# Routing order, batched one-hots and an early normalisation in a two-layer mixture-of-experts block

### What does this kernel compute?

```python
x = x + tanh(g_xattn[0]) * L0_xattn(layernorm(x), ctx)        # fp8-quantised product
x = x + tanh(g_ffn[0])   * L0_ffn(layernorm(x), ...)          # hidden 341
x = x + tanh(g_xattn[1]) * L1_xattn(layernorm(x), ctx, ctx)   # 8 heads of 32 channels
x = x + tanh(g_ffn[1])   * L1_ffn(layernorm(x), ...)          # hidden 224

# L0_ffn: 8 experts, top 2, gates scaled to sum 1 and applied to the experts' outputs
shared = silu(x @ sw1.T) * (x @ sw3.T) @ sw2.T
top_p, top_i = top_k(softmax(x @ wr.T), 2)
out = shared + sum over the 2 experts of gate * (silu(x @ ew1.T) * (x @ ew3.T)) @ ew2.T

# L1_ffn: as above, but chosen by score + bias, and the gate multiplies the expert's input
scores = softmax(x @ gate_w); sel = top_k(scores + bias, 2)
routed_in = x[token] * score
out = shared + scatter_add((silu(routed_in @ w1) * (routed_in @ w3)) @ w2)
```

### What does the change do?

Six edits. (1) In layer one, TensorE's inversion matmuls stand behind the next tile's up-product instead of ahead of it. (2) The sixteen one-hot operations per layer become two, one per choice, and in layer one the pair number moves from `where` to `what` as in layer two. (3) GpSimd splits the gates ahead of all gathers, and VectorE's `split_to_slots` moves from ahead of the last shared `hidden` to behind it. (4) At the attention's start two tiles are normalised ahead of `maximum(0)` and `maximum(1)`, the other two and the preparation of tile 4 behind them. (5) The statistics of tiles 0 to 3 are finished, and these tiles normalised, between the last steps of the attention on VectorE; TensorE turns them and ScalarE copies them ahead of the last tiles' square root. (6) TensorE's dummy transposes ahead of layer two's mixture stand between the pairs now, 8 and 8 instead of 8 and 16. One `hidden` and one `add_shared` move by one wait.

```diff
@@ -251,7 +250,7 @@
         x_final, out_stored = sem("x_final"), sem("out_stored")
 
         L = [Layer(0, A["h0"], sem, W0, xnd[0], yd[0], tg[:, 2:3], False, 4, 0, 2,
-                   (10, 15, 22), (23,)),
+                   (10, 15, 21), (24,)),
              Layer(1, A["h1"], sem, W1, xnd[1], yd[1], tg[:, 3:4], True, 6, 1, 4,
                    (9, 12, 16, 24, 27), (23, 26, 30))]
         w_dram = [A["w0"], A["w1"]]
...
@@ -410,13 +408,11 @@
             def dispatch(l):
 
                 store_rows(l)
+                if l.gated_input:
+                    split_gates(l)
                 pool.wait_ge(l.slots_ready, 2)
                 pool.wait_ge(l.rows_stored, 32)
-                for t in range(l.early, l.early + 2):
-                    gather(l, t)
-                if l.gated_input:
-                    split_gates(l)
-                for t in range(l.early + 2, l.early + AHEAD):
+                for t in range(l.early, l.early + AHEAD):
                     gather(l, t)
 
             def routed(l):
...
@@ -459,9 +455,11 @@
             act.wait_ge(gates_in, 2 * 16)
             s.activation(tg[:, :], gates[:, :], ACT.Tanh).then_inc(tg_ready, 1)
 
-            def square_root(n, after, tiles=slice(0, NT)):
+            def square_root(n, after, tiles=slice(0, NT), meanwhile=None):
 
                 s.preload_act_table(ACT.Sqrt)
+                if meanwhile:
+                    meanwhile()
                 act.wait_ge(var_ready, n)
                 s.activation(small[:, ROOT, tiles], small[:, VAR, tiles], ACT.Sqrt).then_inc(sqrt_ready, 1)
                 if after is not None:
...
@@ -512,12 +510,22 @@
                 weigh_first(i)
 
             def mixture(l):
-                square_root(2 + 2 * l.n, ACT.Exp)
-
-                for j in range(4):
+                def copy_pair(j):
                     act.wait_ge(l.xT_all, j + 1)
                     s.activation(xT[:, :, 2 * j * P:2 * (j + 1) * P], ps[j][:, :].rearrange("p (k t) -> p k t", k=KB),
                                  ACT.Copy).then_inc(l.xT_copied, 1)
+
+                def first_pairs():
+                    copy_pair(0)
+                    copy_pair(1)
+
+                if l.n:
+                    square_root(4, ACT.Exp, slice(4, NT), first_pairs)
+                else:
+                    square_root(2, ACT.Exp)
+                    first_pairs()
+                copy_pair(2)
+                copy_pair(3)
 
                 def fill_routed(t):
                     act.wait_ge(l.up_done, t - 1)
...
@@ -694,8 +702,15 @@
                                       xn[:, 2 * j + i, k * P:(k + 1) * P], ident[:, :])
                     last.then_inc(l.xT_all, 1)
 
-                for j in range(4):
-                    transpose_pair(j)
+                transpose_pair(0)
+                transpose_pair(1)
+                if l.n:
+                    pe.wait_ge(attn_added, NT)
+                    stay_busy(8, 3)
+                    pe.wait_ge(var_ready, 4)
+                    stay_busy(8, 3)
+                transpose_pair(2)
+                transpose_pair(3)
 
                 pe.wait_ge(l.xT_copied, 4)
                 pe.wait_ge(wr_in, 2 * 16)
...
@@ -768,9 +783,9 @@
 
                     pe.wait_ge(l.parts_ready, 1)
                     for m in range(TOPK * NT):
-                        pe.wait_ge(l.place_onehot, m + 1)
-                        last = mm(ps[6][:, 3 * P:3 * P + ROUTED], where[:, m, :],
-                                  what[:, m, :] if l.gated_input else in_tile[:, m, :],
+                        if m % NT == 0:
+                            pe.wait_ge(l.place_onehot, m // NT + 1)
+                        last = mm(ps[6][:, 3 * P:3 * P + ROUTED], where[:, m, :], what[:, m, :],
                                   start=(m == 0), stop=(m == TOPK * NT - 1))
                     last.then_inc(l.slot_psum, 1)
 
...
@@ -821,11 +836,13 @@
                         up(t + 1, after_t)
                         return
                     before_t, after_t = weights(t - 1), weights(t + 1)
-                    if t == l.invert_at:
+                    if t == l.invert_at and l.gated_input:
                         invert()
                     if t + 2 > l.early:
                         transpose_x(t + 2)
                     up(t + 1, after_t)
+                    if t == l.invert_at and not l.gated_input:
+                        invert()
                     if t == l.rank_at:
                         rank_pairs()
                     transpose_h(t)
...
@@ -938,10 +955,6 @@
             spread(NT - 1)
             values(NT - 1)
 
-            pe.wait_ge(attn_added, NT)
-            stay_busy(8)
-            pe.wait_ge(var_ready, 4)
-            stay_busy(16)
 
             mixture(L[1])
 
...
@@ -1239,22 +1252,17 @@
                 mark(v.scalar_tensor_tensor(place_of, tiles_of, float(-P), pos, ALU.mult, ALU.add))
                 last = tt(in_tile, tile_no.unsqueeze(1).to_broadcast([P, TOPK * NT, ROUTED]),
                           tiles_of.unsqueeze(2).to_broadcast([P, TOPK * NT, ROUTED]), ALU.is_equal)
-                if l.gated_input:
-                    mark(last)
-                    rest()
-                    last = tt(what, in_tile, pair_no[:, :].unsqueeze(2).to_broadcast([P, TOPK * NT, ROUTED]), ALU.mult)
-                last.then_inc(l.parts_ready, 1)
+                mark(last)
+                rest()
+                tt(what, in_tile, pair_no[:, :].unsqueeze(2).to_broadcast([P, TOPK * NT, ROUTED]), ALU.mult
+                   ).then_inc(l.parts_ready, 1)
                 between()
                 settle()
-                for m in range(TOPK * NT):
-                    if l.gated_input:
-                        last = v.tensor_scalar(where[:, m, :], place_no[:, :], place_of[:, m:m + 1], None, ALU.is_equal)
-                    else:
-                        last = v.tensor_scalar(where[:, m, :], place_no[:, :], place_of[:, m:m + 1], pair_f[:, m:m + 1],
-                                               ALU.is_equal, ALU.mult)
-                    last.then_inc(l.place_onehot, 1)
-                    if m % NT == NT - 1:
-                        between()
+                for k in range(TOPK):
+                    m = slice(k * NT, (k + 1) * NT)
+                    tt(where[:, m, :], place_no[:, :].unsqueeze(1).to_broadcast([P, NT, P]),
+                       place_of[:, m].unsqueeze(2).to_broadcast([P, NT, P]), ALU.is_equal).then_inc(l.place_onehot, 1)
+                    between()
                 mark(tt(cmp[:, :, :], row(9).unsqueeze(1).to_broadcast([P, ROUTED, E]),
                         tile_no.unsqueeze(2).to_broadcast([P, ROUTED, E]), ALU.is_le))
                 if l.gated_input:
...
@@ -1317,8 +1325,12 @@
 
             def mixture(l):
                 H = l.hidden
-                rstd(1.0, 2 + 2 * l.n)
-                normalise(2 + 3 * l.n, row_of, l.normed)
+                if l.n:
+                    rstd(1.0, 4, slice(4, NT))
+                    normalise(6, row_of, l.normed, range(4, NT))
+                else:
+                    rstd(1.0, 2)
+                    normalise(2, row_of, l.normed)
 
                 def hidden(t):
                     dve.wait_ge(l.silu_done, t + 1)
...
@@ -1365,8 +1377,6 @@
 
                 choose(l, between)
                 place(l, between)
-                if l.gated_input:
-                    split_to_slots(l)
 
                 def step(t):
 
...
@@ -1388,6 +1398,7 @@
                     for i in range(max(len(l.add_at), t - 2 if t > len(l.hidden_at) else 0), t - 1):
                         add_shared(i)
                 if l.gated_input:
+                    split_to_slots(l)
                     slot_gates(l)
                     dve.wait_ge(l.slot_gates, 1)
                 else:
...
@@ -1461,8 +1472,8 @@
                 prepare(0)
                 add_late(L[0], 1)
                 prepare(1)
+                prepare(2)
                 late_product(L[0], 3)
-                prepare(2)
                 add_late(L[0], 2)
                 prepare(3)
             else:
...
@@ -1473,20 +1484,20 @@
                 for i in range(4):
                     prepare(i)
             rstd(1.0 / CH, 3, slice(0, 4))
-            normalise(3, row_of, q_normed, range(4))
+            normalise(3, row_of, q_normed, range(2))
             add_late(L[0], L[0].late - 1)
+            maximum(0)
+            maximum(1)
+            normalise(3, row_of, q_normed, range(2, 4))
             prepare(4)
-            maximum(0)
-            prepare(5)
-            maximum(1)
-            prepare(6)
             maximum(2)
             drain(0)
+            prepare(5)
+            prepare(6)
+            maximum(3)
             prepare(7)
 
             def among_waits(n):
-                if n == 1:
-                    maximum(3)
                 if n == 4:
                     drain(1)
                     invert(0)
...
@@ -1497,7 +1508,7 @@
 
```

(26 more changed lines are left out.)

### What does the profiler show before the change?

The page is one execution under the profiler, slowest core; times in us unless marked ns, Lnnn a source line. Parts: engine busy times, 40 slices in busy tenths (PEclk is TensorE's granted clock), DMA queues, the critical chain, the costliest instruction groups (busy, mean ns, idle before and its releaser), DMA issues.

```text
span 342.7 us, 5292 instructions
## 1 busy us (share of the span) xinstructions
PE 274.3 (80%) x1553; PEld 192.5 (56%) x1553; DVE 191.2 (56%) x525; ACT 121.5 (35%) x339; POOL 93.7 (27%) x124
## 2 busy tenths in 40 slices
PE   0105478989999999999883999997896799999950
PEld 0004256667777777767652777665553466666630
DVE  2899874823333333333379877876585254444346
ACT  2472364022222111111144678986531133332110
POOL 3000430070444444322000000102103626664410
PEclk9999789899999999999998589999999899999996
DMA  6999992030121111111610000000301202222156
GB/s 211 428 429 421 427 386 99 0 94 17 56 68 61 63 61 61 48 37 47 219 43 0 1 2 3 2 0 2 125 0 28 79 18 92 94 92 78 57 177 217
DMA packets 9697, 37.22 MB, mean 109 GB/s; under 512 B 2752, under 2 KB 3776, under 8 KB 8384
## 3 DMA queue, kind: packets, MB, share of 16 engines
q1 hardware_dynamic: 4464, 24.70, 18.1%
q0 software_dynamic: 4224, 12.06, 10.5%
q10 hardware_dynamic: 976, 0.02, 0.2%
HBM read 28.66 MB, written 8.13 MB: 107 GB/s over the span
## 4 chain that ended last, share of the span: by engine, by line
PE 63%; DVE 16%; issue 7%; POOL 5%; DMA 5%; ACT 3%; SPq 0%; POOLq 0%; DVEq 0%; ACTq 0%
PE score L733 22%; PE bank L752 13%; PE bank L899 5%; PE score L888 5%; PE bank L741 3%; PE score L790 3%; POOL yd L407 3%; PE bank L763 2%; DMA x<-in_x 2%; PE bank L911 2%; DVE tmp L956 2%; DMA tmp<-yd 2%; PE score L693 2%; PE bank L921 1%; POOL rows L399 1%
## 5 line engine op out<-in xcount | busy, mean ns | idle before, releaser
L733 PE MATMUL score<-W,tmp 128*128 x232 | 79.8, 480 | 0.4 <-issue 0.4
L752 PE MATMUL bank<-W,tmp 128*128 (+1 forms) x240 | 60.9, 385 | 0.4 <-DVE x L1351 0.3
L1341 DVE COPY tmp<-bank 128x384 f32<-128x384 f32 (+1 forms) x38 | 18.8, 494 | 70.3 <-PE bank L741 70.2
L407 POOL DMA_INDIRECT yd<-tmp,goes_to x38 | 37.5, 988 | 73.4 <-DVE tmp L1347 73.4
L733 PEld LDWEIGHTS score<-W,tmp 128*128 128x128 f32 x232 | 41.1, 190 | 19.6 <-issue 7.7
L399 POOL DMA_INDIRECT rows<-xn,comes_from x38 | 37.9, 997 | 45.6 <-DVE goes_to L1277 34.7
L752 PEld LDWEIGHTS bank<-W,tmp 128*128 128x128 f32 x240 | 42.5, 193 | 4.8 <-issue 0.8
L532 ACT ACTIVATE tmp<-score 128x341 f32<-128x341 f32 (+1 forms) x30 | 13.1, 437 | 59.0 <-PE score L733 59.0
L597 ACT ACTIVATE tmp<-score,negmax 128x256 f32<-128x256 f32 x64 | 29.7, 492 | 5.6 <-DVE negmax L1431 5.0
L525 ACT ACTIVATE tmp<-bank 128x256 f32<-128x256 f32 x38 | 14.6, 384 | 44.6 <-PE bank L763 44.6
L741 PEld LDWEIGHTS bank<-ident,tmp 128*128 128x128 f32 x120 | 15.9, 142 | 20.9 <-issue 8.8
(11 more groups left out here) (181 smaller groups left out, 383.8 us busy)
## 6 DMA issues: line engine op xcount, KB each, us to landing
W<-in_w SPq DMA_DIRECT2D x4, 2132.0 KB, 22.0
W<-in_w SPq DMA_DIRECT2D x4, 1408.0 KB, 38.5
tmp<-yd SPq DMA_DIRECT2D x8, 512.0 KB, 5.6
xn<-rows POOLq DMA_DIRECT2D x4, 512.0 KB, 3.4
W<-in_w SPq DMA_DIRECT2D x1, 1066.0 KB, 10.6
ctx_t<-in_ctx_t SPq DMA_DIRECT2D x2, 512.0 KB, 5.9
x<-in_x SPq DMA_DIRECT2D x2, 512.0 KB, 8.2
ctx_n<-in_ctx_n SPq DMA_DIRECT2D x1, 1024.0 KB, 30.5
```

The source lines that it names most:

```text
L407: g.indirect_dma_start(out=l.yd, out_offset=bass.IndirectOffsetOnAxis(ap=goes_to[:, j:j + 1], axis=0), in_=yrow[j % RING], in_offset=None) ...
L733: last = mm(ps[bank][:, 0:n], tokens, cols(w, k * l.per_kb + at, n), start=(k == 0), stop=(k == KB - 1))
L752: last = mm(bank, hT[t % 2][:, c, :], cols(w, l.down + c * D, D), start=(c == 0), stop=(c == C - 1))
L1341: v.tensor_copy(hT[t % 2][:, 0:l.chunks, :].rearrange("p c t -> p (c t)"), ps[5][:, 0:l.chunks * P]).then_inc(l.hT_by_dve, 1)
```

### How long did it take before?

| | before |
|---|---|
| time, median of 3 runs | 344.93 us (343.74 to 345.28) |
| profiled execution's own time | 344.44 us |
| span of the profiled execution | 342.7 us |
| mean granted TensorE clock | 0.95 |
| PE busy | 274.3 us (80%) |
| DVE busy | 191.2 us (56%) |
| ACT busy | 121.5 us (35%) |
| POOL busy | 93.7 us (27%) |
| chain that ended last | PE 63%, DVE 16%, issue 7%, POOL 5%, DMA 5%, ACT 3% |

### Did it help?

Faster: a run takes 1.3% less time than it did.

The changed kernel takes 339.59 us (median of 4 runs, 339.0 to 341.79) against 345.11 us (4 runs, 343.74 to 346.49): 5.5 us less, ratio 0.987, 95% interval 0.983 to 0.992. The profiled execution took 339.68 us and spans 337.9 us, 4.8 less than the one of before. One of the 13 runs that the kernel before had beside the first experiments, 348.19 us, fell in a slower state and stands in no ratio.

A forecast was written before the change was run, and what follows sets the result against it. TensorE was taken to bound most of the kernel, with the change acting where it waits. Terms 2.2 + 2.0 - 1.2 + 5.2 = 8.2 us gave 336.7 us, range 333 to 341.

The forecast's parts named there:

- The forecast for the stretch: Layer two's gates: parts made ahead of the gathers and hidden product ahead of the split save 5.2 us.
- the attention's start: Second attention's start: two normalisations and one preparation move behind the first maximum; only VectorE's gaps can be saved, 2 us.
- the first gap: Attention start: TensorE idles 4.75 us until the exponentials; work moved behind the first maximum is worth 1.9 us.
- Layer one's routing: Layer one: with the product put ahead of the inversion matmuls, 2.2 us come off the path.
- the half-paced product: Layer one's product behind the inversion matmuls runs at half pace, 4.23 instead of 2.46 us.
- The attention's end: Before layer two: halved normalisation gains 1.3 us, extra VectorE work delays the last inversion about 2.5 us; net loss 1.2 us.
- The rival: Displaced VectorE work drops TensorE's clock, GpSimd sets the routed rhythm, gate gain lost: about 347 us; slower by over 0.5%: 0.04.

The follow-up runs named there:

- the first experiments: Gate edit alone, routing edits alone, old attention-start order in the changed kernel, and its gap filled with dummy transposes; the kernel before ran beside them at 343.52 us.

### Why was the prediction right and where it was wrong?

The forecast was 336.7 us, 8.2 less than before, within 333 to 341; the kernel took 339.59 us, 5.5 less. Direction and range held, the sum was too large. Distances below are taken between instructions of one profiled execution for each kernel.

**The main cause of the gain** is that GpSimd splits layer two's gates into their parts ahead of its gathers instead of behind the first two. Before, VectorE waited 3.73 us for the parts and TensorE 4.81 us for the hidden product queued behind. With the two moves of the gate edit alone (GpSimd's split ahead of the gathers, VectorE's split to slots behind the hidden product) the kernel took 339.67 us beside 343.52, ratio 0.986; with GpSimd's move alone 338.84 beside 343.96, ratio 0.986 again. The stretch from layer two's router product to its first routed up-product fell from 27.71 us to 23.37 and 23.58. Part of that is the clock: behind the 4.81 us of idleness it was granted at 0.5 for 3.4 us, and the four matmuls of the next product took 2.05 us; with GpSimd's move alone it stayed at 1.0 there and they took 1.10. The forecast for the stretch was 5.2 us; in the changed kernel 4.8 came. 0.46 of these are not there with the gate edit alone, and most of them go with the batched one-hots: the first gather starts 17.81 us behind the router product instead of 18.16. What is left is the second gathered tile's landing, 1.53 us that TensorE waits. The forecast gave both moves the credit; VectorE's is worth 0.2 us. The 4.8 us are also the whole difference of the two profiled spans, since the other distances cancel: 2.53 us less up to the attention, then 1.30, 0.81 and 0.5 us more. The product behind the wait, in the kernel before and with GpSimd's move alone:

```profile
267.74 2.05 PE L752 MATMUL bank<-W,tmp 128*128 128x256 f32 x4
...
263.41 1.10 PE L750 MATMUL bank<-W,tmp 128*128 128x256 f32 x4
```

**The step that failed is the attention's start.** The forecast said that VectorE is nearly full there, that only its gaps can be saved, and put 2.0 us on that. Nothing was saved: from the first to the seventh of the attention's score steps the changed kernel took 22.94 us, the kernel before 21.64. The reading of the first gap was right: the third score step came 4.51 us behind the first instead of 5.92, and the fifth still had these 1.4 us. Missed was what had been pushed back to make room. VectorE's second drain, the copy that frees a bank for TensorE's next transposes, now stood behind three preparations and a maximum instead of one of each. TensorE waited 0.96 us for it, and at the sixth score step the changed kernel was 20.17 us behind the first, where three executions in the old order with the same 17.06 us of half clock were at 20.17, 20.28 and 20.35. The last distance to the seventh step, 2.77 us instead of 2.08 to 2.27, goes with the clock, which came back 1.4 us into the sixth step in the changed kernel and at most 0.4 us into it in these three. The kernel before had a shorter stretch at half clock, 13.66 us, and was at 19.56. How long the half clock lasts varies between executions: in the old order it was 13.66 us twice and 17.06 three times.

Two more kernels bear on the drain. Once 24 dummy transposes on TensorE had filled the gap behind the first two score steps and kept the clock up, TensorE waited 3.96 us for that drain; this kernel took 339.25 us. With the drain moved forward too the seventh step came 18.82 us behind the first, so the drain's place in VectorE's queue was what held the early start up. But the kernel took 338.66 us, not told apart from 339.59. Its one trace has new waits of 1.55 and 1.89 us and the half clock later, where TensorE sets the pace; it is of the slowest of five executions, so why the median did not follow is not shown.

**Layer one's routing** was forecast at 2.2 us, and the attention did start 2.53 us earlier. That the two are close is luck. With these edits alone the kernel took 343.82 us beside 343.52, ratio 0.999 (0.995 to 1.003). The forecast took the half-paced product, 4.23 us, for a cost of the code. It belonged to that one execution: in both other executions of the same routing code, in kernels where only the gates' order was changed, the clock stayed up and the product behind the inversion took 2.55 and 2.54 us. One of them:

```profile
65.70 2.55 PE L731 MATMUL score<-W,xT 128*128 128x341 f32 x8
```

Whether the old order makes such a fall of the clock likelier is open; it stood there in one execution of three, and with the new order in none of five. From layer one's router product to its first routed up-product these two took 21.2 us and the five with the new routing 19.8 to 19.9, so 1.3 us are the code's. At the attention's start, 179.13 and 179.19 us against 177.86 to 179.22, about 0.9 are left (179.16 less the mean, 178.28). In the one trace of the routing edits alone, half clock for 10 us around layer two's gates, instead of 3.4, then takes such a gain back; that is what this one execution shows.

**The attention's end** was forecast to lose 1.2 us, and lost 0.81: from the seventh score step to layer two's router product 42.84, 42.85 and 42.84 us in three kernels with the new order and the clock up, against 42.03 to 42.08 in four with the old. The mechanism was as told: VectorE's extra work delayed the last inversion, and TensorE waited 1.41 us for it. The last normalisation started 2.1 us later (40.06 instead of 37.95 us behind the seventh score step) and not 2.5, and its halving gave back the 1.3 us of the forecast.

**The rival** named for a slower kernel, GpSimd's rhythm giving the gate gain back in the routed tiles, did not happen: from the first routed up-product on 71.1 us against 70.6.

The Trainium skill, TensorE: Matmul & The Clock Gate, section HAM oscillation, says that a matmul loop whose waits are too long finds the array throttled when it resumes. This case agrees, with the third score step running at a granted clock of 0.5 behind 3.35 us of idleness, and at 1.0 when dummy transposes filled it. The Trainium skill, TensorE: Matmul & The Clock Gate, section What's actually happening, has the full clock come back once the array has been busy for a while. Here the two differ: from 183 to 199 us the changed kernel has TensorE busy 15.04 of 16 us with the granted clock at 0.50. The measurement decides: these score steps and transposes did not bring the full clock back for 16 us.

### What carries over to other kernels?

When a small operation of one engine feeds the critical path and stands behind unrelated transfers in that engine's queue, move it first: one such move alone ran at ratio 0.986, where all six edits ran at 0.987. When an early step is moved forward in a queue that is nearly full, look up who waits for each step that was pushed back: here the wait moved to one of them. A product at half pace in one profile is not yet a cost of the code; look whether a second execution shows it in the same place.

### What did the hardware show that was not expected?

The granted clock fell in different places in executions of the same code, and stayed at half through busy stretches. TensorE's windows in the changed kernel:

```profile
180.00:182.00 2.00, 0.00 (x0) 1.00 0.00 0
182.00:183.00 1.00, 0.32 (x2) 0.85 0.00 0
183.00:199.00 16.00, 15.04 (x84) 0.50 0.01 2
199.00:200.00 1.00, 1.00 (x8) 0.62 0.00 0
```

TensorE was busy 15.04 of 16 us at 1.2 GHz and got 2.4 GHz back only at the end of it. In the execution of before, the clock fell within the 4.75 us of idleness and stayed at half for 13.66 us, of which

```profile
186.00:199.00 13.00, 12.38 (x63) 0.50 0.00 1
```

Twelve runs of the kernel before lay between 342.09 and 346.97 us, which is more than most of this change's parts are worth. The distances between landmarks told edits apart where the medians could not: from the seventh score step to layer two's router product 42.03 us in the old order and 42.84 in the new, and from there to the first routed up-product 27.71 and 27.74 us in two kernels with the old gate order.

A comparison of a whole group of one-hots, 1024 elements in one operation, took 1.22 us on VectorE, eight single ones of 128 elements 1.38 us, so the batching saved 0.16 us a group in layer two. Before and after:

```profile
256.44 1.38 DVE L1251 TENSOR_SCALAR quant<-place_no,rank 128x128 f16<-128x128 f16 x8
...
256.03 1.22 DVE L969 TENSOR_TENSOR quant<-place_no,rank 128x1024 f16<-128x1024 f16 x1
```
